# Differential attention: the heads' norm in pieces inside the attention core, gates in the head, output product by features

**Trace summary.** The page is one execution under the profiler, slowest core; times in us unless marked ns, Lnnn a source line. Parts: engine busy times, 40 slices in busy tenths (PEclk is TensorE's granted clock), DMA queues, the critical chain, the costliest instruction groups (busy, mean ns, idle before and its releaser), DMA issues. The chain is left out here.

```text
span 8841.3 us, 112434 instructions
## 1 busy us (share of the span) xinstructions
PE 6616.3 (75%) x38245; PEld 3477.4 (39%) x38245; DVE 4900.4 (55%) x11128; ACT 3490.1 (39%) x8186; POOL 853.8 (10%) x1265
## 2 busy tenths in 40 slices
PE   4796776968678776778669686696866878677876
PEld 2243433434334333344334343343443434334433
DVE  2484545755366644766348564475535755366634
ACT  1163423625245342444325342273423625245432
POOL 0000101010010101101010010100001010010101
PEclk9897777978678787888779786797777968688777
DMA  1200012001030001200122001200102001020011
GB/s 49 59 23 1 19 29 66 16 14 22 13 70 12 15 20 33 54 8 15 20 48 46 1 15 32 66 16 4 26 18 66 16 15 21 22 64 8 15 20 34
DMA packets 239750, 245.22 MB, mean 28 GB/s; under 512 B 75150, under 2 KB 184018, under 8 KB 238962
## 3 DMA queue, kind: packets, MB, share of 16 engines
q1 hardware_dynamic: 229906, 221.70, 11.3%
q10 hardware_dynamic: 9216, 15.77, 0.7%
HBM read 158.74 MB, written 77.24 MB: 27 GB/s over the span
## 5 line engine op out<-in xcount | busy, mean ns | idle before, releaser
L804 DVE TENSOR_REDUCE partmax<-PS 114x1 f32<-114x342 f32 x5760 | 2577.3, 505 | 693.1 <-PE PS L687 533.7
L776 ACT ACTIVATE P<-PS 114x342 f32<-114x342 f32 x4192 | 1611.4, 460 | 1651.1 <-PE PS L707 1223.5
L687 PE MATMUL PS<-k_pair,q_pair 96*114 96x342 bf16 (+1 forms) x1584 | 606.3, 429 | 394.7 <-PEq L50 189.4
L723 PE MATMUL PS<-P,vv 114*32 114x342 f32 x8384 | 816.6, 464 | 0.0
L776 ACT ACTIVATE gates<-PS 114x342 f32<-114x342 f32 x1424 | 547.2, 461 | 191.9 <-PE PS L707 163.6
L687 PE MATMUL PS<-FB 96*114 96x342 bf16 (+1 forms) x1584 | 534.4, 354 | 1.8 <-DMA parts<-scr_qa 0.7
L687 PEld LDWEIGHTS PS<-k_pair,q_pair 96*114 96x114 bf16 (+1 forms) x1584 | 243.8, 155 | 718.4 <-DVE partmax L804 308.6
L902 PE MATMUL PS<-xT,gammaT 64*85 64x342 f32 (+1 forms) x1152 | 460.5, 515 | 56.1 <-POOL FB L962 50.3
L707 PE MATMUL PS<-q_pair,k_pair 99*114 99x342 bf16 (+1 forms) x1584 | 498.8, 325 | 1.4 <-DMA tmp<-mparts 1.3
L687 PE MATMUL PS<-tmp 96*114 96x342 bf16 (+1 forms) x1296 | 487.7, 417 | 14.5 <-DVE partmax L804 12.5
L707 PE MATMUL PS<-FB 99*114 99x342 bf16 (+1 forms) x1584 | 461.7, 323 | 8.1 <-ACT P L776 4.1
(11 more groups left out here) (441 smaller groups left out, 10724.2 us busy)
## 6 DMA issues: line engine op xcount, KB each, us to landing
P<-scr_w SPq DMA_DIRECT2D x384, 171.0 KB, 3.2
scr_qa<-parts SPq DMA_DIRECT2D x16, 384.8 KB, 4.4
scr_ka<-P SPq DMA_DIRECT2D x16, 384.8 KB, 6.0
scr_qa<-parts SPq DMA_DIRECT2D x24, 256.5 KB, 7.4
scr_ka<-P SPq DMA_DIRECT2D x24, 256.5 KB, 7.1
q_pair<-scr_qa SPq DMA_DIRECT2D x32, 192.4 KB, 4.2
tmp<-scr_qa SPq DMA_DIRECT2D x32, 192.4 KB, 4.6
scr_qa<-parts SPq DMA_DIRECT2D x8, 769.5 KB, 9.7
```

Of the source, the lines that this page charges most:

```text
L687: last = nc.tensor.matmul(o[:, 0:CW], q[0:rows_a, t // 3, PT * (t % 3):PT * (t % 3) + PT], chunk(k[0:rows_a], kc), start=True, stop=not (m ...
L723: last = nc.tensor.matmul(accumulator(s, u), vv[:, j, 32 * v:32 * v + 32], ring(m, u), start=(j == 0), stop=(j == n_keys(stages[s][1]) - 1))
L776: nc.scalar.activation(ring(m, u), PS[0:PT, n % 3, 0:CW], ACT.Exp).then_inc(raised, 1)
L804: nc.vector.tensor_reduce(part[:, s % 2, row_of(u), t % 3, kc:kc + 1], PS[0:PT, 3 + n % 3, 0:CW], AX.X, ALU.max).then_inc(taken, 1)
```

**Old kernel.**

| | before |
|---|---|
| median of 3 runs | 8840.16 us (8838.87 to 8850.91) |
| the profiled execution's time | 8842.92 us |
| its span | 8841.3 us |
| PE (matmul) busy | 6616.3 us, 75% |
| DVE busy | 4900.4 us, 55% |
| ACT busy | 3490.1 us, 39% |
| POOL busy | 853.8 us, 10% |
| maxima of all cores, L804, x5760 | 2577.3 us, 505 ns each |
| mean granted TensorE clock | 0.794 of full speed |

**Computes.**

```python
q = x @ Wq; k, v = jnp.split(x @ Wkv, 2, axis=-1)       # 16 maps of 16, 8 values of 32
attn = jax.nn.softmax(jnp.einsum('bhid,bhjd->bhij', q * scale, k), axis=-1)
attn = attn.reshape(b, H, 2, n, n)
attn = attn[:, :, 0] - lam * attn[:, :, 1]
out = jnp.einsum('bhij,bhjd->bhid', attn, v)
mu = jnp.mean(out, axis=-1, keepdims=True)
var = jnp.var(out, axis=-1, keepdims=True)
out = (out - mu) * jax.lax.rsqrt(var + LN_EPS) * ln_gamma + ln_beta
out = out * (1.0 - LAMBDA_INIT)
out = out.transpose(0, 2, 1, 3).reshape(b, n, H * 2 * DH)
out = out * jax.nn.sigmoid(x @ Wg + bg)
return out @ Wout + bout
```

**Change tried.** The head of the layer makes the gates and keeps them, and it loads the queries ahead of three of its pairs of stores. Group 0 of the core waits for the transfers of one score map at a time. `combine` is a generator: VectorE does one operation of a turn after each maximum, in all three cores that use this function. The differential combination also forms the negated sum, the squares and the variance of its six heads; GpSimd takes the root and does the four products and sums of norm and gate, and VectorE does these four for the last stage. The gate-and-norm step, the transposing step and the token-wise product become one step: heads are transposed, projected by features in two halves on 64 rows each, and folded and transposed back with one product.

```diff
+                    finish = chain(pool, finished)
+                    for _, _, kind, s in turns:
+                        if kind == 0:
+                            split_maxima(s)
+                            pool.wait_ge(max_split, s + 1)
+                        elif normed_heads:
+                            pool.wait_ge(spread, s + 1)
+                            root, operands_of = normed_heads
+                            root(finish, s)
+                            if s < NS - 1:
+                                heads, rstd, *rows = operands_of(s)
+                                finish(nc.gpsimd.tensor_tensor(heads, heads, rstd, ALU.mult))
+                                finish(nc.gpsimd.tensor_tensor(heads, heads, rows[0], ALU.mult))
+                                finish(nc.gpsimd.tensor_tensor(heads, heads, rows[1], ALU.add))
+                                finish(nc.gpsimd.tensor_tensor(heads, heads, rows[2], ALU.mult))
...
-                        if g not in have:
+                        if g == 0 and (g, u) not in have:
+                            have.add((g, u))
+                            pe.wait_ge(heads_in[u], 32)
...
-                            combine(dve, link, *stages[s], PS[0:PT, TB, 0:384].rearrange("p (t u n) -> p t u n", t=3, u=G), (turn_free, n + 1))
-                    turn = 0
+                            yield from combine(dve, link, *stages[s], PS[0:PT, TB, 0:384].rearrange("p (t u n) -> p t u n", t=3, u=G), (turn_free, n + 1), spread)
+                    def all_turns(due):
+                        for turn in range(2 * NS):
+                            while due[0] < min(turns[turn][0] + 2, turns[min(turn + 1, 2 * NS - 1)][0]):
+                                yield
+                            yield from take_turn(turn)
...
-                        while turn < 2 * NS and min(turns[turn][0] + 2, turns[min(turn + 1, 2 * NS - 1)][0]) <= n + 1:
-                            take_turn(turn)
-                            turn += 1
+                        due[0] = n + 1
+                        next(between, None)
...
+                    if normed_heads:
+                        dve.wait_ge(finished, 5 * (NS - 1) + 1)
+                        heads, rstd, *rows = normed_heads[1](NS - 1)
+                        link(nc.vector.tensor_tensor(heads, heads, rstd, ALU.mult))
+                        link(nc.vector.tensor_tensor(heads, heads, rows[0], ALU.mult))
+                        link(nc.vector.tensor_tensor(heads, heads, rows[1], ALU.add))
+                        link(nc.vector.tensor_tensor(heads, heads, rows[2], ALU.mult))
...
# differential_head, TensorE and ScalarE
+                    for j in range(5):
+                        if j >= 3:
+                            pe.wait_ge(valued, j - 2)
+                        for t in range(2 * j, min(2 * j + 2, NT)):
+                            last = nc.tensor.matmul(PS[0:PT, (20 + j) % 8, 256 * (t % 2):256 * (t % 2) + 256], tile(xT, t), W["aWg"][:, :], start=True, stop=True)
+                        last.then_inc(product, 1)
...
+                        nc.scalar.activation(own_gates[:, t0:t1, :], bank, ACT.Sigmoid).then_inc(gated, 1)
...
# differential_attention: combine
-                nc.vector.tensor_tensor(heads[:, :, :, 0:31], both[:, :, :, 0, 0:31], both[:, :, :, 1, 0:31], ALU.add)
+                link(nc.vector.tensor_tensor(heads[:, :, :, 0:31], both[:, :, :, 0, 0:31], both[:, :, :, 1, 0:31], ALU.add))
+                yield
+                s = NC * g + c
+                link(nc.vector.tensor_reduce(heads[:, :, :, 31:32], heads[:, :, :, 0:31], AX.X, ALU.add, negate=True))
+                yield
+                link(nc.vector.tensor_tensor(square, heads, heads, ALU.mult))
+                yield
+                link(nc.vector.tensor_reduce(total, square, AX.X, ALU.add))
+                yield
+                nc.vector.tensor_scalar(of_heads(1, s), stat[:, 3, 0:6], 1.0 / 32, 1e-5, ALU.mult, ALU.add).then_inc(spread, 1)
...
# differential_attention: behind the core
-                    link(nc.vector.tensor_reduce(a3[:, :, 31:32], a3[:, :, 0:31], AX.X, ALU.add, negate=True))
-                    link(nc.vector.tensor_tensor(t3, a3, a3, ALU.mult))
-                    link(nc.vector.reduce_sum(stat[:, 2, :], t3, AX.X))
...
-                    link(nc.vector.tensor_tensor(a3, a3, bcast(stat[:, 0, :], 32), ALU.mult))
-                    link(nc.vector.tensor_tensor(a3, a3, ln_g[:, :].unsqueeze(1).to_broadcast([PT, 72, 32]), ALU.mult))
-                    link(nc.vector.tensor_tensor(a3, a3, ln_b[:, :].unsqueeze(1).to_broadcast([PT, 72, 32]), ALU.add))
-                    dve.wait_ge(consumed, len(to_gates))
-                    link(nc.vector.tensor_tensor(att[:, :, :], att[:, :, :], gates[:, :, :], ALU.mult))
...
-            to_features([att[:, :, 0:128], att[:, :, 128:256]], 128, [FA[:, 0, :], FA[:, 1, :]], pad=False)
-            token_products(64, lambda t: [(tile(FA[:, 0], t), aWout[:, 0, :]), (tile(FA[:, 1], t), aWout[:, 1, :]), (ones_row[:, :], aBout[:, :])], add_to_h)
+                    def project(c):
+                        pe.wait_ge(copied, 2 * c + 2)
+                        for half in range(2):
+                            last = nc.tensor.matmul(PS[64 * half:64 * half + 64, 6 + c % 2, 0:CW], aWout[:, half, :], chunk(turned_heads[:, half, :], c),
+                                                    start=True, stop=True, skip_group_check=True)
+                        last.then_inc(output, 1)
+
+                    def turn_back(c):
+                        pe.wait_ge(gathered, c + 1)
+                        for t in range(3):
+                            last = nc.tensor.matmul(PS[0:PT, c, D * t:D * t + D], tile(folded, 3 * c + t), fold[:, :], start=True, stop=True)
+                        last.then_inc(folded_out, 1)
+
+                    turn_heads(0)
+                    turn_heads(1)
+                    project(0)
+                    turn_heads(2)
+                    project(1)
+                    turn_back(0)
+                    project(2)
+                    turn_back(1)
+                    turn_back(2)
```

More of the change, by code:

```diff
@@ L36, in build @@
     stack = ExitStack()
-    pool_sems = [stack.enter_context(nc.semaphore(f"step_{n}")) for n in range(19)]
-    assert pool_sems[-1].num - pool_sems[0].num == 18
+    pool_sems = [stack.enter_context(nc.semaphore(f"step_{n}")) for n in range(27)]
+    assert pool_sems[-1].num - pool_sems[0].num == 26
     def sb(name, shape, dt=fp32):
@@ L44, in step @@
     @contextmanager
-    def step(*names):
+    def step(*names, ends_transfers=False):
         used = pool_sems[0:len(names)]
+        assert len(names) <= 22
         with nc.Block() as block:
             yield (block, *used)
-        nc.all_engine_barrier(sems_to_clear=range(used[0].num, used[-1].num + 1))
+        last = pool_sems[-1] if ends_transfers else used[-1]
+        nc.all_engine_barrier(sems_to_clear=range(used[0].num, last.num + 1))
     def chain(eng, sem):
@@ L148, in build @@
         x2 = of_late(4688, TP)
-        mod_b2, mod_br = of_late(8018, 1), of_late(8019, 1)
+        mod_b2, mod_br, out_bias = of_late(8018, 1), of_late(8019, 1), of_late(8020, 1)
+        own_gates = of_late(5714, 256 * NT)[0:PT].rearrange("p (t n) -> p t n", n=256)
         routing_rows = tmp[0:8 * NT, 0, 0:PT]
@@ L512, in load_queries, with stacked_attention @@
                 q = by_chunk(buffers[u // 2][0])
-                eng.dma_start(q[0:K, :, u % 2, :], scr.rearrange("h r s n -> h (r s) n")[u]).then_inc(group_0_in, 16)
+                eng.dma_start(q[0:K, :, u % 2, :], scr.rearrange("h r s n -> h (r s) n")[u]).then_inc(heads_in[u], 16)
         def load_keys(eng, buffers, scr, K, shared):
             for u in range(4):
-                eng.dma_start(buffers[u // 2][1][0:K, u % 2, :], scr.rearrange("h r s n -> h (r s) n")[u // 2 if shared else u]).then_inc(group_0_in, 16)
+                eng.dma_start(buffers[u // 2][1][0:K, u % 2, :], scr.rearrange("h r s n -> h (r s) n")[u // 2 if shared else u]).then_inc(heads_in[u], 16)
         sums = FA[:, 0, 0:2 * CW].rearrange("p (a n) -> p a n", a=2)
-        def stacked_attention(nh, d, scr_q, scr_k, shared_keys, width, shared_values, causal, bias, keys_each, pair_buffers, ring_tiles, n_stores, combine):
+        def stacked_attention(nh, d, scr_q, scr_k, shared_keys, width, shared_values, causal, bias, keys_each, pair_buffers, ring_tiles, n_stores, combine, normed_heads=None):
             K = 6 * d
@@ L627, in _ @@
                     if slots == 1:
-                        sp.wait_ge(parts_stored, 16 * n_stores)
+                        sp.wait_ge(stored, 16 * n_stores)
                     for s, (g, c) in enumerate(stages):
@@ L653, in _, with split_maxima @@
                                 clear(nc.gpsimd.memset(q[0:PT, :, :], 0.0))
-                    for s in range(NS):
+                    def split_maxima(s):
```

(90 more changed lines are left out.)

38 lines of the change are left out of this document (17 added, 21 removed).

**Effect.** New time over old: 0.9841, so faster.

The changed kernel took 8701.81 us (median of 4, 8689.92 to 8713.60) against 8840.11 us of the kernel before, a ratio of 0.9841 with a 95% interval of 0.9829 to 0.9852: 138 us less, 17.3 us for each of the 8 batch elements. 22.4 us each were forecast.

The account below looks back on a forecast made before the run. The prediction took little-overlapped tail work and TensorE's 2.11 us core loop as bounds: 28.4 us from the tail less 6 us in the core, 22.4 us times 8 elements, 180 us, giving 8660 us, range 8615 to 8735 us.

Parts of the forecast that it names:

- The tail: Last combination's reciprocal to the next layer's first operation: 43.95 us falls to 15.5 us, a gain of 28.4 us per element.
- the combination: In the tail that is left: the combination's four operations and four more, about 2.6 us.
- the root with its wait: In the tail that is left: the root on GpSimd, at most the 1.83 us of its nine-column form.
- the products: In the tail that is left: four products of the last stage, 1.5 us.
- the first barrier: In the tail that is left: a barrier ahead of the output step, 0.8 us.
- the output step: In the tail: six copies with lead-in, projection, copy with bias, three transposes back and addition, about 8 us.
- the last barrier: In the tail that is left: a barrier behind the output step, 0.8 us.
- VectorE's new work in the core: Core: four new operations add about 1.1 us per stage, partly filling idle time; charged 0.5 us for 12 stages, 6 us.
- Spreading: Core: one operation per maximum fills two loops, whose idle takes 0.66 us, and some of today's stall comes back.
- The gates in the head: Head of the layer: gates stand behind key loads and stores that already set its end, so they cost nothing.
- GpSimd's products as a brake on VectorE: Core: shared memory access slows nine maxima per stage by 0.25 us, nothing hidden: 41 us, about 8940 us; slower 0.03.

**Why the prediction was right in direction and range, and where its sum was off.**

The main cause of the measured gain is the shorter tail of the layer. In the kernel before, 43.4 us (mean of eight batch elements) passed from the attention core's last combination to the next layer, for gates, full-width norm, transposes and token-wise product, with little else running; in the changed kernel 16.7 us pass. 26.6 us for each of 8 elements are 213 us. 75 us of them were given back elsewhere, net, and the kernel became 138 us faster (ratio 0.9841, 0.9829 to 0.9852).

The forecast's sum for one element was 28.4 us from the tail less 6 us in the core, 22.4 us. Measured, 17.5 us: 26.6 from the tail; less 2.6 in the first two of the core's twelve stages, 7.1 in the next nine, plus 0.8 in what follows them; less 3.6 in the head of the layer; plus 3.6 in the grouped layer, a later one; less 0.2 elsewhere. The forecast put the head at nothing and doesn't name the grouped layer; these two, 3.6 us each, cancel.

- The tail. The forecast rebuilt it from the rows of the old one: 15.5 us left. Measured: 16.4 us in the element it was read from, 16.7 in the mean. Term by term in that element: the combination 3.0 us instead of 2.6, the root with its wait 1.5 instead of 1.8, the products 1.5 as forecast, the first barrier 1.1 instead of 0.8, the output step 8.5 instead of 8, the last barrier 0.8.
- VectorE's new work in the core. The forecast said that four new operations per stage, spread one behind each maximum so that they fill idle time, would cost 0.5 us in each of 12 stages, 6 us. They cost more in fewer stages: nine stages grew from 20.10 to 20.91 us each, and with three of the four operations left out a stage took 20.09 us. So 1.06 us of work costs 0.82 us; hardly any of it was hidden. The first two stages have no combination in them, and the stretch behind the twelfth maximum became 0.8 us shorter. So 7.1 less 0.8, 6.3 us, is near the forecast's 6 by luck: the cost of a stage was too small and the number of stages too large. Why the idle 0.33 us in each loop of four maxima hid so little wasn't tried.
- Spreading. The forecast said that spreading gives some of the old stall back. For the four old operations no gain shows: with them and one more of 0.17 us spread, a stage took 20.09 us, and with the four bunched 20.10 us. For eight it is what makes the change possible: with all eight done at once a stage took 25.3 us in the mean, and the kernel 9049 us, 2.3% slower than before. TensorE then waited 1.88 us in one piece in each of these stages, and its granted clock fell to 0.50 of full speed again and again, for 3 to 48 us; meanwhile a weighing (eight products with the values) took 1.37 us instead of 0.78.
- The gates in the head. The forecast put them at nothing, and that was wrong. Left out of the head (in a kernel with the old order of loads and stores), they made the head 1.6 us shorter and the first two stages of the core 2.6 us, together 4.2 us for each element; the kernel took 8664.53 instead of 8688.75 us. A part of the 2.6 is a load of the exponential's function table, 1.28 us, which the sigmoids made necessary: before, the tables were switched in the tail; now one switch stands ahead of the core's first exponential, and TensorE, which waits for that exponential, idles 0.47 us. How much of the 2.6 us it costs in all wasn't separated. The Trainium skill, "ScalarE: Activation LUTs", section "Table sets: the hidden batching unit", puts exponential and sigmoid in different sets. The trace agrees, with a load at each change between the two. The page's section "What ACT_TABLE_LOAD costs" gives 1283 ns for a load and 1380 ns for a drain on top of it. The trace agrees with the load, 1.28 us, and shows no drain here: the exponential starts 1.30 us behind the load's start. The length of these two stages also goes with the granted clock: at the core's entry it is still 0.50, 1.2 GHz (a score block by keys takes 0.49 us instead of 0.31), and it rose to 1.00 19 to 46 us behind the first negated maximum with the gates and 16 to 28 us without. That part wasn't tried alone. The 1.6 us of the head lie in SyncE's last four store issues, which take 5.2 us with the gates and 3.7 us without; the order of the transfers was the same in both kernels, and what holds these four longer stays open.
- The order of loads and stores in the head, which the forecast passed over. In the changed kernel SyncE waited 2.6 us for the first six stores before it could load queries, with twelve store issues still behind that wait; the next step doesn't begin before the last issue. With three pairs of stores in front of the query loads again the head was 2.2 us shorter.
- GpSimd's products as a brake on VectorE, the forecast's strongest way to a slower kernel, didn't show: without them a stage took the same 20.91 us. The maxima read PSUM and kept their 505 ns. The Trainium skill, "GPSIMD Engine Reference", section "1. Specifications", says that the SBUF interfaces are shared with VectorE, with contention for VectorE operations in a two-port mode or with two SBUF inputs. The trace agrees in one place: the product of the reciprocals, with two SBUF inputs, took 0.36 us in the eight instances that ran beside a GpSimd product, one at each core's end, and 0.16 to 0.17 us in the other 88. A sum of 186 elements, with two SBUF inputs too, took 0.35 us beside one and 0.34 us alone.
- The wait by score map (TensorE starts a core when the loads of its first map have landed, not of all four), which the forecast didn't price. It changed nothing in the differential core, whose loads have landed when its step begins, but the other two attention cores use it too. With all four maps awaited again the kernel took 8740.93 us (ratio 0.9882, 0.9866 to 0.9899), and the first block of the grouped core stood 4.7 us later. That time is above the forecast's range of 8615 to 8735 us (0.9882 of the kernel before is 8736 us, on its edge). So the time lay within the range partly by luck: a gain that the forecast hadn't counted made up for the costs in the head.

**What to carry to other kernels.**

Work that stands alone between a core and the next layer is worth nearly its full time, and can be priced row by row; what it costs where it moves to must be priced as carefully. Ask of each engine that receives work which table, which queue order and which first instruction of the next step it touches: here an engine that is busy for 40% of the time made TensorE wait behind a table load at the start of each of these cores. In a loop that feeds TensorE with little slack, spread eight small operations between the units of the loop: here it kept a stage at 20.9 us instead of 25.3. With four of them it made no difference.

**What the runs showed of the hardware.**

In the kernel with all eight operations at once, TensorE waited 1.88 us (2.50 us between two weight loads) in a loop that is otherwise dense, and 1.4 us later its granted clock fell to 0.50 of full speed, 1.2 GHz, from about 501.6 to 511.9 us. Not every such wait was followed at once by a fall: there were 72 waits and 59 falls in the eight cores. The bunch of four operations before the change, with waits of up to 0.52 us (1.15 us between two weight loads), left the clock at 1.00 over the same stretch. The loss by the clock was larger than the stall: the whole 1.88 us on top of a stage of 20.10 us makes at most 22.0 us, the stages with a clock of 0.95 or more took 21.9 to 22.3 us, and the mean stage took 25.3.
